# Plain fp32 products for pair 5's W_gcn and W_att, pair 0's shifts first, and new instruction orders in a four-layer graph kernel

## The diff under test

Pair 5 joins `WHOLE_GCN` and `WHOLE_ATT`. Pair 0's two shifts move ahead of pair 1's statistics on VectorE; the score constant's step moves behind pair 1's `h0lo`, and its product on TensorE behind pair 1's transposes. Four warm-up products instead of six stand before the score product, three instead of two before W2's first. All other orders and the banks are set anew, and layers 0 and 2 share one statistics buffer (`max(s - 1, 0)`), which pays for the two further fp32 buffers. Of the tables only the rows spoken of are shown:

```diff
 SP_ORDER = {
-    "ldx": [(0, 1), 2, 9, 10, 13, 14, 17, 20],
-    "ldsm": [3],
-    "ldwv": [4],
-    "ldw": [5, 6, 7, 21, 22, 23, 24],
-    "ldbk": [8],
-    "lda": [11, 12, 18, 19, 25, 26, 27, 28],
+    "ldx": [(0, 1), 2, 8, 17, 18, 19, 20, 28],
+    "ldwv": [3],
+    "ldsm": [4],
+    "ldw": [5, 6, 7, 9, 21, 25, 26],
+    "lda": [10, 11, 12, 14, 15, 16, 23, 27],
+    "ldbk": [13],
...
 PE_ORDER = {
-    "turn0": [(0, 1), 4, 14, 15, 27, 31, 54, 55],
+    "turn0": [(0, 1), 3, 14, 15, 29, 30, 55, 63],
     "score": [2],
-    "sconst": [3],
-    "w2": [5, 6, 18, 19, 34, 37, 67, 68],
+    "sconst": [4],
+    "w2": [5, 6, 18, 19, 33, 34, 66, 72],
...
 ACT_ORDER = {
-    "h0": [(0, 1), 3, 20, 23, 38, 42, 62, 76],
-    "h0hi": [(2, 7), 8, 25, 27, 46, 49, 78, 86],
-    "whi": [(4, 5), 9, 12, 39, 40, 72, 97],
-    "uhi": [6],
+    "h0": [(0, 1), 4, 20, 23, 34, 39, 72, 81],
+    "h0hi": [(2, 3), 8, 25, 27, 44, 45, 78, 89],
+    "whi": [(5, 6), 9, 10, 54, 58, 59, 62],
+    "uhi": [7],
...
 DVE_ORDER = {
-    "stats0": [(0, 1), 6, 22, 25, 35, 36, 47, 49],
-    "aggr0": [(2, 3), 8, 23, 26, 39, 40, 80, 88],
-    "vare0": [(4, 5), 9, 24, 30, 41, 42, 83, 96],
-    "shift0": [(7, 10), 11, 27, 33, 45, 46, 92, 107],
-    "h0lo": [(12, 16), 18, 37, 38, 71, 76, 122, 135],
-    "wlo_d": [(13, 14), 19, 20, 66, 68, 113, 147],
-    "ulo": [15],
-    "consts": [17],
+    "stats0": [(0, 4), 8, 20, 29, 39, 40, 45, 48],
+    "aggr0": [(1, 5), 9, 21, 33, 42, 43, 51, 57],
+    "vare0": [(2, 6), 10, 23, 36, 49, 54, 62, 71],
+    "shift0": [(3, 7), 11, 30, 38, 53, 58, 103, 120],
+    "h0lo": [(12, 13), 17, 46, 47, 76, 77, 119, 140],
+    "wlo_d": [(14, 15), 19, 24, 81, 82, 118, 153],
+    "ulo": [16],
+    "consts": [18],
...
-    "a3lo": [139, 142, 155, 156, 195, 229],
+    "a3lo": [133, 139, 159, 160, 195],
...
-    "a4lo": [214, 216, 258, 261, 268, 275],
+    "a4lo": [217, 218, 241, 262, 267],
...
-WARM_UPS = {('turn0', 0): 16, ('turn0', 1): 2, ('score', 0): 6, ('turn0', 2): 2, ('w2', 0): 2}
+WARM_UPS = {('turn0', 0): 16, ('turn0', 1): 2, ('score', 0): 4, ('turn0', 2): 2, ('w2', 0): 3}
...
-WHOLE_GCN = (6, 7)
-WHOLE_ATT = (6, 7)
+WHOLE_GCN = (5, 6, 7)
+WHOLE_ATT = (5, 6, 7)
...
-        stats = sb("stats", [P, 5, pairs, G, 6])
+        stats = sb("stats", [P, 4, pairs, G, 6])
...
-                    last = dve.bn_stats(stats[:, s, p, b, :], xs[:, p, b, :])
+                    last = dve.bn_stats(stats[:, max(s - 1, 0), p, b, :], xs[:, p, b, :])
```

More of the change, by code:

```diff
@@ L28 @@
 SP_ORDER = {
-    "ldx": [(0, 1), 2, 9, 10, 13, 14, 17, 20],
-    "ldsm": [3],
-    "ldwv": [4],
-    "ldw": [5, 6, 7, 21, 22, 23, 24],
-    "ldbk": [8],
-    "lda": [11, 12, 18, 19, 25, 26, 27, 28],
-    "ldgb": [15],
-    "ldwa": [16],
+    "ldx": [(0, 1), 2, 8, 17, 18, 19, 20, 28],
[4 more added lines that the diff above has]
+    "ldbk": [13],
+    "ldwa": [22],
+    "ldgb": [24],
     "out": [29, 30, 31, 32, 33, 34, 35],
@@ L41 @@
 PE_ORDER = {
-    "turn0": [(0, 1), 4, 14, 15, 27, 31, 54, 55],
+    "turn0": [(0, 1), 3, 14, 15, 29, 30, 55, 63],
     "score": [2],
-    "sconst": [3],
[3 rows of a table removed]
+    "sconst": [4],
[3 rows of a table added]
     "w10c": [10],
[L49 to L60, removed]
+    "trT": [12, 13, 27, 28, 49, 51, 84, 89],
+    "tin": [16, 17, 31, 32, 52, 53, 90, 91],
+    "tout": [20, 21, 35, 36, 54, 60, 93, 94],
+    "amT": [26, 39, 43, 56, 67, 68, 73, 92],
[4 rows of a table added]
+    "wgcn": [70, 71, 80, 81, 98, 112, 116, (117, 120)],
+    "late": [74],
+    "s4row": [86, 87, 100, 106, 115, 123, 125, (129, 131)],
+    "agg4": [96, 102, 109, 119, 121, 127, 130, (133, 135)],
     "watt": [111, 122, 124, 126, 128, 132, 134, (136, 137)],
@@ L64 @@
 ACT_ORDER = {
-    "h0": [(0, 1), 3, 20, 23, 38, 42, 62, 76],
-    "h0hi": [(2, 7), 8, 25, 27, 46, 49, 78, 86],
-    "whi": [(4, 5), 9, 12, 39, 40, 72, 97],
-    "uhi": [6],
-    "bhi": [10],
[4 rows of a table removed]
[L74 to L88, removed]
+    "h0": [(0, 1), 4, 20, 23, 34, 39, 72, 81],
+    "h0hi": [(2, 3), 8, 25, 27, 44, 45, 78, 89],
+    "whi": [(5, 6), 9, 10, 54, 58, 59, 62],
+    "uhi": [7],
+    "bhi": [11],
[4 rows of a table added]
+    "trans": [21, 22, 40, 41, 70, 71, 112, 114],
+    "trt": [24, 26, 42, 43, 73, 74, 113, 122],
+    "inner": [28, 29, 48, 49, 76, 79, 123, 124],
+    "amt": [46, 57, 64, 82, 95, 96, 110, 127],
+    "h2": [47, 50, 67, 77, 83, 111, 130, 132],
+    "h2hi": [56, 66, 75, 80, 93, 121, 134, 135],
+    "hwagg": [68, 69, 84, 85, 108, 131, 140, 141],
+    "h3": [86, 87, 94, 97, 125, 142, 148, (149, 156)],
+    "a3hi": [88, 90, 102, 103, 126, 147, 150, (153, 157)],
+    "later": [106],
+    "h4": [107, 109, 128, 136, 145, 158, 159, (168, 169)],
+    "th": [115, 116, 133, 143, 152, 161, 165, (171, 173)],
+    "lth": [117, 118, 138, 144, 154, 162, 166, (172, 175)],
+    "e4": [119, 120, 139, 146, 155, 163, 167, (174, 177)],
+    "a4hi": [129, 137, 151, 160, 164, 170, 176, (178, 179)],
     "outl": [180],
@@ L92 @@
 DVE_ORDER = {
[5 rows of a table removed]
-    "wlo_d": [(13, 14), 19, 20, 66, 68, 113, 147],
-    "ulo": [15],
-    "consts": [17],
[L101 to L108, removed]
[10 rows of a table removed]
-    "gpre": [144, 145, 160, 170, 200, 237, 243, (246, 253)],
[10 rows of a table removed]
[5 rows of a table added]
+    "wlo_d": [(14, 15), 19, 24, 81, 82, 118, 153],
+    "ulo": [16],
+    "consts": [18],
+    "deg": [22, 26, 28, 55, 72, 75, 93, 105],
+    "blo": [25],
+    "degmax": [27, 41, 44, 65, 90, 108, 109, 130],
+    "att": [31, 32, 60, 61, 84, 96, 156, 169],
+    "rdeg": [34, 50, 78, 89, 102, 113, 114, 147],
+    "rrow": [35, 37, 68, 69, 94, 97, 161, 172],
[12 rows of a table added]
+    "gpre": [146, 148, 165, 171, 199, 235, 245, (246, 255)],
[10 rows of a table added]
 }
 POOL_ORDER = {
-    "rstd0": [(0, 1), 2, 4, 5, 6, 8, 14, 15],
+    "rstd0": [(0, 1), 2, 4, 5, 6, 10, 19, 30],
     "awsum": [3],
[3 rows of a table removed]
-    "self": [13, 25, 36, 39, 44, 54, 75, 76],
[3 rows of a table removed]
-    "resc": [33, 48, 55, 56, 57, 77, 83, 94],
-    "gscale": [38, 40, 53, 58, 68, 80, 87, (90, 91)],
[3 rows of a table removed]
[4 rows of a table added]
+    "self": [15, 16, 26, 45, 47, 59, 68, 69],
+    "gt": [21, 22, 46, 53, 62, 65, 81, 84],
+    "rstd3": [31, 37, 48, 52, 61, 77, 85, (87, 93)],
+    "gscale": [35, 40, 54, 55, 63, 78, 86, (88, 95)],
+    "resc": [42, 44, 49, 50, 66, 67, 90, 94],
[3 rows of a table added]
 }
@@ L150 @@
     "score": [2],
-    "sconst": [0],
+    "sconst": [1],
     "late": [4],
[3 rows of a table removed]
-    "trT": [4, 5, 2, 6, 2, 3, 6, 6],
-    "w10": [(0, 1), (2, 3), (0, 1), (4, 5), (4, 5), (6, 7), (2, 3), (0, 1)],
-    "amT": [2, 4, 4, 0, 0, 6, 4, 2],
[3 rows of a table removed]
[L162 to L165, removed]
[3 rows of a table added]
+    "trT": [0, 1, 5, 6, 1, 1, 6, 6],
+    "w10": [(2, 3), (4, 5), (2, 3), (0, 1), (6, 7), (4, 5), (4, 5), (2, 3)],
+    "amT": [4, 2, 0, 1, 3, 7, 5, 7],
[3 rows of a table added]
+    "wgcn": [5, 6, 4, 1, 5, 0, 2, (3, 1)],
+    "s4row": [0, 6, 7, 0, 0, 1, 2, (4, 4)],
+    "agg4": [4, 1, 1, 0, 3, 6, 5, (5, 6)],
+    "watt": [(2, 3), (6, 7), (4, 5), (0, 1), (2, 3), (6, 7), (2, 3), (7, 6)],
 }
-WARM_UPS = {('turn0', 0): 16, ('turn0', 1): 2, ('score', 0): 6, ('turn0', 2): 2, ('w2', 0): 2}
+WARM_UPS = {('turn0', 0): 16, ('turn0', 1): 2, ('score', 0): 4, ('turn0', 2): 2, ('w2', 0): 3}
 WARM_BANK = 7
 SCORES_LATER = 0
-WHOLE_GCN = (6, 7)
-WHOLE_ATT = (6, 7)
+WHOLE_GCN = (5, 6, 7)
+WHOLE_ATT = (5, 6, 7)
 SUMS_ON_PE = ()
@@ L666, in aggr @@
                 for b in range(lo, hi):
-                    last = dve.bn_aggr(moments[:, s, p, b, :], stats[:, s, p, b, :])
+                    last = dve.bn_aggr(moments[:, s, p, b, :], stats[:, max(s - 1, 0), p, b, :])
                 last.then_inc(done[f"moments{s}"], hi - lo)
```

## What the kernel has to compute

```python
h = relu(layernorm(x)); x = x + L0(h, adj)     # Xw = h @ Wv + bv; scores; transition = normalised adj * exp(leaky_relu)
                                               # relu(sum_k transition^k h Wk[k] + bk[k]), k = 0..2
h = relu(layernorm(x)); x = x + L1(h, adj)     # relu([h, mean-aggregated h] @ W.T)
h = relu(layernorm(x)); x = x + L2(h, adj)     # relu(An @ h @ kernel + bias), An = D^-1/2 (A + I) D^-1/2   (W_gcn)
h = relu(layernorm(x)); x = x + L3(h, adj)     # s = (h @ w) @ a; A = exp(leaky(8 tanh((s_i + s_j)/8))) * adj
                                               # A normalised by row, times the row sums of adj; (A @ h) @ w     (W_att)
```

## Baseline

| | |
|---|---|
| median of 3 runs | 153.91 us (153.82 to 154.02) |
| profiled execution, its own time | 153.93 us |
| its span (slowest core, core 4; all cores 150.4 to 152.2) | 152.2 us |
| granted TensorE clock | 1.0 of full speed |
| TensorE products busy | 145.1 us (95%) |
| VectorE busy | 109.3 us (72%) |
| ScalarE busy | 98.9 us (65%) |
| Pool busy | 57.3 us (38%) |
| first product with weights (W2) starts | 13.26 us |
| W2's first rounding copy on ScalarE starts | 9.89 us, straight behind pair 1's normalisation |
| one subtraction for a low part of an aggregate, VectorE | 682 ns, 12 of them |

### One profiled run, no edit

One profiled execution on the slowest core, in us unless ns is written; L12 is line 12 of the kernel. 1 busy time (PEld: TensorE's weight loads), 2 busy tenths in 40 slices (PEclk: granted clock), 3 DMA queues, 4 the chain that ended last, 5 costly groups with the idle time before them and its releaser, 6 DMA issues. The chain is left out here.

```text
span 152.2 us, 3270 instructions; the slowest of 8 cores (150.4 to 152.2 us)
## 1 busy us (share of the span) xinstructions
PE 145.1 (95%) x906; PEld 129.1 (85%) x906; DVE 109.3 (72%) x432; ACT 98.9 (65%) x234; POOL 57.3 (38%) x121
## 2 busy tenths in 40 slices
PE   7789999999999999999999999999979998989992
PEld 7689888988898888888999888889868797879991
DVE  1445768199594315394866989958899899899892
ACT  3085797579865962923897767578947588377840
POOL 3220120301601691038993018721824643425220
DMA  5799992000000000000000000000000002002264
GB/s 103 178 328 273 219 307 82 2 0 4 0 0 0 2 6 0 0 0 0 6 0 0 2 0 4 0 0 0 0 2 4 2 2 69 0 0 75 69 207 138
DMA packets 6253, 7.94 MB, mean 52 GB/s; under 512 B 726, under 2 KB 4188, under 8 KB 6236
## 3 DMA queue, kind: packets, MB, share of 16 engines
q1 hardware_dynamic: 6092, 7.62, 17.3%
q10 hardware_dynamic: 144, 0.13, 0.3%
HBM read 5.65 MB, written 2.10 MB: 51 GB/s over the span
## 5 line engine op out<-in xcount | busy, mean ns | idle before, releaser
L410 POOL TENSOR_TENSOR rstd<-var_eps,minus_half 128x2 f32<-128x2 f32 (+1 forms) x35 | 23.7, 683 | 75.1 <-DVE var_eps L672 75.0
L484 ACT ACTIVATE h_of<-xs,shift,rstd 128x256 f32<-128x256 f32 x48 | 26.1, 597 | 12.0 <-DVE shift L677 10.4
L661 DVE BATCH_NORM_STATS2 stats<-xs 128x6 f32<-128x256 f32 x64 | 23.5, 412 | 5.2 <-DMA xs<-in_x 5.2
L710 DVE SCALAR_TENSOR_TENSOR xs<-banks,xs 128x512 f32<-128x512 f32 x16 | 10.9, 687 | 10.4 <-PE banks L976 5.6
L848 PE MATMUL banks<-wts_hi,agg_hi 128*128 128x256 f32 x48 | 14.4, 300 | 0.2 <-DVE agg_lo L734 0.2
L848 PE MATMUL banks<-wts_hi,agg_lo 128*128 128x256 f32 x48 | 13.5, 281 | 0.0
L848 PE MATMUL banks<-wts_lo,agg_hi 128*128 128x256 f32 x48 | 13.5, 281 | 0.0
L848 PE MATMUL banks<-wts_hi,h2t_hi 128*128 128x512 f32 x32 | 13.0, 407 | 0.0
L848 PE MATMUL banks<-wts_hi,h2t_lo 128*128 128x512 f32 x32 | 12.6, 395 | 0.0
L848 PE MATMUL banks<-wts_lo,h2t_hi 128*128 128x512 f32 x32 | 12.6, 395 | 0.0
L855 PE MATMUL banks<-ident,h_of 128*128 128x128 f32 x64 | 9.5, 275 | 2.3 <-ACT h_of L484 1.4
(11 more groups left out here) (116 smaller groups left out, 406.6 us busy)
## 6 DMA issues: line engine op xcount, KB each, us to landing
xs<-in_x SPq DMA_DIRECT2D x7, 256.0 KB, 6.4
wts<-in_w SPq DMA_DIRECT2D x7, 256.0 KB, 8.6
out<-xs SPq DMA_DIRECT2D x7, 256.0 KB, 2.2
adj_sb<-in_adj SPq DMA_DIRECT2D x8, 128.0 KB, 7.7
xs<-in_x SPq DMA_DIRECT2D x2, 128.0 KB, 2.6
wv_t_sb<-in_wv_t SPq DMA_DIRECT2D x1, 256.0 KB, 5.1
w_att_t_sb<-in_w_att_t SPq DMA_DIRECT2D x1, 256.0 KB, 8.3
gcn_bias_row<-in_b_gcn SPq DMA_DIRECT2D x1, 128.0 KB, 6.8
```

Of the source, the lines that this page charges most:

```text
L410: pool.tensor_tensor(rstd[:, s, p, lo:hi], var_eps[:, s, p, lo:hi], minus_half[:, 0:hi - lo], ALU.pow)\
L484: last = act.activation(h_of[s][:, p % RING, b, :], xs[:, p, b, :], ACT.Relu, bias=shift[:, s, p, b:b + 1], scale=scale[:, p, b:b + 1])
L661: last = dve.bn_stats(stats[:, s, p, b, :], xs[:, p, b, :])
L710: dve.scalar_tensor_tensor(out=xs[:, p, lo:hi, :], in0=change, scalar=0.0, in1=xs[:, p, lo:hi, :], op0=ALU.max, op1=ALU.add).then_inc(done ...
```

## A guess before measuring

Loads and pair 0's layer norm bound the start, TensorE the stretch to about 127 us, VectorE as tightly as TensorE the tail. 0.6 plus 0.7 off, 0.3 on, about 1.0 us off: 152.9 us, range 152.1 to 154.2.

## On the chip

The kernel now needs 0.92% less time.

| | before | after |
|---|---|---|
| median (9 executions each) | 153.97 us (153.52 to 154.57) | 152.76 us (151.59 to 153.30) |
| ratio to before | | 0.9908, 95% interval 0.989 to 0.9926 |
| profiled execution, its own time | 153.93 us | 151.59 us |
| its span, slowest core (all cores) | 152.2 us (150.4 to 152.2) | 149.9 us (149.3 to 149.9) |
| first product with W2, by core | 11.38 to 13.26 us | 12.05 to 12.55 us |

The time fell by 1.21 us, but the profiled execution fell by 2.34. The profiled one after is the shortest of its nine; in seven of the other eight, one or two cores show a mean granted clock of 0.989 and end about 1.3 us behind the rest. The shortest execution thus flatters the change, and the experiments come back to these slowed cores.

The account below looks back on a forecast made before the run.

Parts of the forecast that it names:

- The start: Before about 13 us: pair 0's shifts first lets its chain begin some 1.2 us sooner, of which 0.6 us counted.
- The products: Pair 5's two plain products: each costs TensorE 0.2 to 0.35 us more, about 0.5 together; 0.3 us on in the sum.
- VectorE's relief: In the tail, two subtractions of 0.68 us go from VectorE; of these 1.36 us, 0.7 counted as time off.
- The wait of a product for its subtraction: In the tail, this wait was to go with VectorE's two subtractions, counted within the 0.7 us off.
- The orders: New everywhere; little to gain or lose while TensorE's full stretch, about 13 to 127 us, stays full; no term in the sum.
- The rival named: New orders open 1 us of waits in TensorE's full stretch, W2's load leaves the start 0.2 us: about 154.4 us; slower 0.16.

## Review

### Why the total came true and its parts did not

The forecast was 152.9 us, within 152.1 to 154.2, and 152.76 us was measured. That the total came out is luck: two errors cancelled, a gain that was not seen and a gain that was given back.

**Main cause.** The stretch from the first product with W2 to the last product became 1.7 us shorter (136.2 to 134.5 us on a core), by the new orders (with their banks and order of loads) and pair 5's plain products together. With the old start put back into the changed kernel, this alone measured 0.9921 of before (0.9895 to 0.9947; 152.42 us), the stretch again 134.4 to 134.5 us; on the latest core of its profile W2's first product came 0.4 us later than before, which takes back part of the 1.7. The start, timed alone in the kernel before, gave nothing in the median: 1.0001 (0.9973 to 1.0028).

**The start, forecast at 0.6 us off.** The mechanism was right and the trace shows it: the first shift no longer waits for pair 1's load and is 2.3 us sooner, W2's first product came from 13.26 to 12.55 us on the slowest core, and its spread over the cores shrank from 1.9 to 0.5 us. As the forecast said, not all of it arrives: TensorE is busy with warm-up products (their results are not used) and starts the first transpose at 7.56 us instead of 8.02. What the forecast did not see is the clock. With the new start only four warm-up products, not six, stand ahead of the score product. On single cores the granted clock then fell to one half for 3.4 us, just as W2's products began, and such a core ended about 1.1 us later. The time is that of the slowest of eight cores, so one is enough: 23 of 39 executions of the four kernels with this start (the changed one, and three with parts of the change undone) had one, and none of 93 with the old one. With two warm-up products all 11 executions had one, with six none of three, with eight none of five; with six the changed kernel took 151.91 us, 0.9889 of before (0.9863 to 0.9915). So the fewer warm-ups took back much of what the earlier start gave: timed alone, the start took 152.99 to 153.70 us in the four executions without a slowed core and 153.87 to 154.37 in the six with one, against 153.59 before. How much exactly stays open, as the intervals of the changed kernel with four warm-ups, with six and with the old start overlap. The Trainium skill, "TensorE: Matmul & The Clock Gate", section "Part 1: The HAM clock gate", states two clock levels, 1.2 and 2.4 GHz, and that activity is what releases the higher one; the two granted levels of these traces agree. That the profile counts TensorE as busy for 3.25 of the 3.41 us before the fall shows only that products were in flight.

**The products, forecast at 0.3 us on TensorE and 0.7 us off by VectorE's relief, 0.4 net.** Put alone into the kernel before, under the old orders, they gave 0.25 us, which its interval does not tell from nothing: 0.9985 (0.997 to 1.0001). The wait of a product for its subtraction, which the forecast counted with them, was not there: none of TensorE's four waits hung on pair 5's subtractions, and all four stayed. Under the new orders they are worth 1.0 us of the stretch: with pair 5 split again in the changed kernel, TensorE waits 0.56 us until 122.7 us for the first subtraction and 0.51 us until 143.4 us for a copy by ScalarE, which comes late behind the second. The size of the term depends on the order it stands in, and the forecast read it from rows of the old one.

**The orders: the step that failed.** The forecast counted them as nothing, since "the full stretch of TensorE leaves little to gain or lose by them". They shorten the stretch by 0.7 us with split products, and they make the plain products worth 1.0 us instead of 0.2 to 0.3. A stretch that reads as full still held 0.86 us of wait at 110.8 us, and 1.8 us in all to the end. More was covered by products in flight: start to start, TensorE's products other than those with W_gcn and W_att came 2.3 us closer together, while the waits that the profile lists fell by 1.1. Which of the new tables does it, TensorE's, VectorE's or Pool's order, the banks or the loads, was not separated. The 0.86 us wait was for a bank; moving this bank alone, with the plain products, gave nothing (1.0007), as TensorE then waited for VectorE elsewhere. What the traces show beside it is a VectorE with less to do: it loses 3.0 us of busy time, of which the two subtractions are 1.4 and the shorter products of `h` and `wa_row` 1.5 (16 times 516 less 421 ns). Three of the 16 took 0.84 to 1.00 us, each while Pool worked on a 128x256 tile, and make up all of the 1.5; under the new orders none is over 0.43 us. The Trainium skill, "SBUF — State Buffer", section "SBUF: two separate sides", says that VectorE with two SBUF inputs and Pool lock each other out of a shared pair of ports; the 0.94 us product against 0.42 agrees. That these collisions are what the orders are worth is read from the traces and was not tried: no run moved Pool's order alone.

**The rival named**, new waits of 1 us in TensorE's stretch and a start held by W2's load, did not come: the waits fell from 1.8 to 0.7 us, and W2's first product came 0.7 us sooner on the slowest core. What cost time at the start was the clock.

### What to carry to other kernels

When a start is shortened, look at the granted clock of every core over several executions and not at one profile: filler that looks spare may be what holds the clock, and the slowest of eight cores pays. Read the worth of a step from the order that it will stand in; one wait may only move when it is removed alone, as the bank's did here. Worth trying, though no run here shows its gain by itself: place large Pool work where VectorE does not stand on the path, not beside its short links.

### What the runs showed of the hardware

- TensorE's clock fell from 1.00 to 0.50 at 11.26 us and came back at 14.68 us, after 3.25 us of "busy" in 3.41 that held mostly products of one or two columns, transposes and a few warm-up products. The share of slowed cores goes with the warm-up products ahead of them: 29 of 88 cores with two, 10 of 72 in the changed kernel with four, none of 24 with six, none of 40 with eight.
- A VectorE shift of 128x2 took 0.76 us instead of 0.16 while Pool worked on 128x256 tiles, and three of 16 products of 128x256 took 0.84 to 1.00 us instead of 0.42. Another product beside such a tile took 0.41.
